# First block of an RWKV and local-attention kernel: elementwise work moved from GpSimd to VectorE, numerator in two tile groups, rotary tables made in the loop's block

### What is the reference?

```python
# first layer (RWKV), all rows of a sequence of 1024 x 128
h = layer_norm(x, ln1_w, ln1_b); hh = time_shift(h)
xk, xv, xr = (h * m + hh * (1 - m) for m in (att_tmk, att_tmv, att_tmr))
k, v, sr = xk @ Wk.T, xv @ Wv.T, sigmoid(xr @ Wr.T)
# wkv, per channel, step by step (w = -exp(time_decay), u = time_first)
ww = u + kt;  qq = maximum(pp, ww);  e1 = exp(pp - qq);  e2 = exp(ww - qq)
y = (e1 * aa + e2 * vt) / (e1 * bb + e2)
ww2 = pp + w; qq2 = maximum(ww2, kt); e1b = exp(ww2 - qq2); e2b = exp(kt - qq2)
aa, bb, pp = e1b * aa + e2b * vt, e1b * bb + e2b, qq2
x = x + (sr * y) @ Wo.T
h = layer_norm(x, ln2_w, ln2_b); hh = time_shift(h)
kk = square(relu(xk @ Wkey.T))          # 512 wide
x = x + sigmoid(xr @ Wrec.T) * (kk @ Wval.T)
x = _layernorm(x0 + x)
# then 6 layers: qkv = shift_tokens(x) @ Wqkv, 16 heads of 64, q and k l2-normalised and
# rotated (cos, sin and a scale per position), windows of 32 with one look back, @ Wo, + x;
# then layer norm, @ W1, a * gelu(gate), @ W2, + x;  at the end _layernorm(x0 + that)
```

### What does the change do?

In the first block these go from GpSimd to VectorE: the second half of both subtractions ahead of the exponentials, the products `e2bv` and `e2v`, the sum `xsum`, and the three low parts, each set at a place in VectorE's order. The numerator (`num`, `num2`, `y`) stays on GpSimd, in two groups of columns, and VectorE receives the first group before it takes the second reciprocal. ScalarE rounds the third part of the weights behind its last sigmoid. GpSimd makes the first layer's four tables in the loop's block, two before its memsets and two behind them, with a semaphore for the first two. The diff, without the declarations:

```diff
 
-        def low_part(pool, layer, n):
-            pool.wait_ge(w_high, 3 * layer + n + 1)
-            nc.gpsimd.tensor_tensor(w_lo[:, layer % 2, third(n)].bitcast(F32R), w_whole[:, (3 * layer + n) % 2],
-                                    w_hi[:, layer % 2, third(n)], ALU.subtract).then_inc(w_split, 1)
+        def low_part(eng, ops, layer, n):
+            eng.wait_ge(w_high, 3 * layer + n + 1)
+            ops.tensor_tensor(w_lo[:, layer % 2, third(n)].bitcast(F32R), w_whole[:, (3 * layer + n) % 2],
+                              w_hi[:, layer % 2, third(n)], ALU.subtract).then_inc(w_split, 1)
 
...
                 "mix_k", "mix_v", "mix_r", "proj_k", "proj_v", "proj_r", "k", "v", "sr", "decay", "negdecay", "pp_pre",
-                "pp_kept", "pp", "dec_a", "dec_b", "dec", "qq", "out_a", "out_b", "outw", "bb", "e2bv", "aa", "e2v", "den",
+                "pp_kept", "pp", "dec_a", "dec", "qq", "out_a", "outw", "bb", "e2bv", "aa", "e2v", "den",
                 "num", "den2", "num2", "rden", "y", "rwkv", "wo", "x1", "norm2", "tr2",
...
 
-                    pool.wait_ge(R["pp_pre"], 1)
-                    nc.gpsimd.tensor_tensor(dec[:, 1, 0:PRE], k_[:, 0:PRE], pre_pp[:, 1:PRE + 1], ALU.subtract)
-                    pool.wait_ge(R["pp"], 1)
-                    nc.gpsimd.tensor_tensor(dec[:, 1, main], k_[:, main], pp[:, 1:MAIN + 1], ALU.subtract).then_inc(R["dec_b"], 1)
-                    pool.wait_ge(R["qq"], 1)
-                    nc.gpsimd.tensor_tensor(outw[:, 0, :], pp[:, 0:MAIN], qq[:], ALU.subtract).then_inc(R["out_b"], 1)
-                    pool.wait_ge(R["dec"], 1)
-                    pool.wait_ge(R["v"], 2)
-                    nc.gpsimd.tensor_tensor(e2bv[:], dec[:, 1, :], v_, ALU.mult).then_inc(R["e2bv"], 1)
                     pool.wait_ge(R["outw"], 1)
-                    nc.gpsimd.tensor_tensor(e2v[:], outw[:, 1, :], v_[:, main], ALU.mult).then_inc(R["e2v"], 1)
-
+                    pool.wait_ge(R["sr"], 1)
                     pool.wait_ge(R["aa"], 1)
-                    nc.gpsimd.tensor_tensor(num[:], outw[:, 0, :], aa[:, main], ALU.mult).then_inc(R["num"], 1)
-                    pool.wait_ge(R["num"], 1)
-                    pool.wait_ge(R["e2v"], 1)
-                    nc.gpsimd.tensor_tensor(num[:], num[:], e2v[:], ALU.add).then_inc(R["num2"], 1)
-                    pool.wait_ge(R["num2"], 1)
-                    pool.wait_ge(R["sr"], 1)
-                    nc.gpsimd.tensor_tensor(num[:], num[:], sr[:], ALU.mult).then_inc(R["y"], 1)
-
-                    low_part(pool, 0, 0)
                     for q, group in enumerate(GROUPS):
-                        tiles = tiles_of(group)
-                        rstd_of(pool, mv[:, tiles], ve[:, tiles], rstd[:, tiles], len(group), R["aggr"], R["var"], R["rstd"], q + 3)
-
-                    nc.gpsimd.tensor_tensor(xsum[:], x1r[:], x_main, ALU.add).then_inc(R["sum_a"], 1)
+                        cols = cols_of(group)
+                        after = slice(PRE + cols.start, PRE + cols.stop)
+                        nc.gpsimd.tensor_tensor(num[:, cols], outw[:, 0, cols], aa[:, after], ALU.mult).then_inc(R["num"], 1)
+                        pool.wait_ge(R["num"], q + 1)
+                        pool.wait_ge(R["e2v"], 1)
+                        nc.gpsimd.tensor_tensor(num[:, cols], num[:, cols], e2v[:, cols], ALU.add).then_inc(R["num2"], 1)
+                        pool.wait_ge(R["num2"], q + 1)
+                        nc.gpsimd.tensor_tensor(num[:, cols], num[:, cols], sr[:, cols], ALU.mult).then_inc(R["y"], 1)
+
+                    for n in (3, 5):
+                        for q, group in enumerate(GROUPS):
+                            tiles = tiles_of(group)
+                            rstd_of(pool, mv[:, tiles], ve[:, tiles], rstd[:, tiles], len(group), R["aggr"], R["var"], R["rstd"], q + n)
                     pool.wait_ge(const_loaded, 2 * 16)
-                    for n in (1, 2):
-                        low_part(pool, 0, n)
                     pool.wait_ge(qk_loaded, 16)
-                    for n in range(4):
-                        i = scale_table(nc.gpsimd, 0, n)
-                    i.then_inc(tab_ready, 1)
-                    for q, group in enumerate(GROUPS):
-                        tiles = tiles_of(group)
-                        rstd_of(pool, mv[:, tiles], ve[:, tiles], rstd[:, tiles], len(group), R["aggr"], R["var"], R["rstd"], q + 5)
 
...
                     act.wait_ge(R["dec_a"], 1)
-                    act.wait_ge(R["dec_b"], 1)
                     nc.scalar.activation(dec, dec, ACT.Exp).then_inc(R["dec"], 1)
                     act.wait_ge(R["out_a"], 1)
-                    act.wait_ge(R["out_b"], 1)
                     nc.scalar.activation(outw, outw, ACT.Exp).then_inc(R["outw"], 1)
...
                     i.then_inc(R["sr"], 1)
-                    for n in range(3):
+                    for n in range(2):
                         high_part(act, 0, n)
...
                         nc.scalar.activation(sg[:, tiles_of(group), :], in_bank(q, group), ACT.Sigmoid).then_inc(R["sig"], 1)
+                    high_part(act, 0, 2)
 
...
                                                    ALU.add, ALU.subtract)
+                    nc.vector.tensor_tensor(dec[:, 1, 0:PRE], k_[:, 0:PRE], pre_pp[:, 1:PRE + 1], ALU.subtract)
                     dve.wait_ge(R["pp_kept"], 1)
...
                     dve.wait_ge(R["pp"], 1)
-                    nc.vector.scalar_tensor_tensor(dec[:, 0, main], pp[:, 0:MAIN], w, pp[:, 1:MAIN + 1], ALU.add, ALU.subtract)\
-                        .then_inc(R["dec_a"], 1)
+                    nc.vector.scalar_tensor_tensor(dec[:, 0, main], pp[:, 0:MAIN], w, pp[:, 1:MAIN + 1], ALU.add, ALU.subtract)
+                    nc.vector.tensor_tensor(dec[:, 1, main], k_[:, main], pp[:, 1:MAIN + 1], ALU.subtract).then_inc(R["dec_a"], 1)
                     nc.vector.scalar_tensor_tensor(qq[:], k_[:, main], u, pp[:, 0:MAIN], ALU.add, ALU.max).then_inc(R["qq"], 1)
                     dve.wait_ge(R["qq"], 1)
-                    nc.vector.scalar_tensor_tensor(outw[:, 1, :], k_[:, main], u, qq[:], ALU.add, ALU.subtract)\
-                        .then_inc(R["out_a"], 1)
+                    nc.vector.scalar_tensor_tensor(outw[:, 1, :], k_[:, main], u, qq[:], ALU.add, ALU.subtract)
+                    nc.vector.tensor_tensor(outw[:, 0, :], pp[:, 0:MAIN], qq[:], ALU.subtract).then_inc(R["out_a"], 1)
 
...
                     nc.vector.tensor_tensor(qq[:], outw[:, 0, :], bb[:, main], ALU.mult).then_inc(R["den"], 1)
+                    dve.wait_ge(R["v"], 2)
+                    nc.vector.tensor_tensor(e2bv[:], dec[:, 1, :], v_, ALU.mult).then_inc(R["e2bv"], 1)
+                    dve.wait_ge(R["den"], 1)
+                    nc.vector.tensor_tensor(qq[:], qq[:], outw[:, 1, :], ALU.add).then_inc(R["den2"], 1)
                     dve.wait_ge(R["e2bv"], 1)
...
                                                  ALU.mult, ALU.add).then_inc(R["aa"], 1)
-                    dve.wait_ge(R["den"], 1)
-                    nc.vector.tensor_tensor(qq[:], qq[:], outw[:, 1, :], ALU.add).then_inc(R["den2"], 1)
+                    nc.vector.tensor_tensor(e2v[:], outw[:, 1, :], v_[:, main], ALU.mult).then_inc(R["e2v"], 1)
                     dve.wait_ge(R["den2"], 1)
...
                         dve.wait_ge(R["rden"], q + 1)
+                        dve.wait_ge(R["y"], q + 1)
                         nc.vector.tensor_tensor(num[:, cols], num[:, cols], qq[:, cols], ALU.mult).then_inc(R["rwkv"], 1)
...
                     reciprocal(0)
+                    receive(0)
                     reciprocal(1)
-                    dve.wait_ge(R["y"], 1)
-                    receive(0)
 
...
                         normalise(hn, x1r, group, R["rstd"], q + 3, R["norm2"])
+                    low_part(dve, nc.vector, 0, 0)
                     for q, group in enumerate(GROUPS):
...
                                                            ALU.mult, ALU.add).then_inc(s, 1)
+                    low_part(dve, nc.vector, 0, 1)
                     for q, group in enumerate(GROUPS):
...
 
+                    nc.vector.tensor_tensor(xsum[:], x1r[:], x_main, ALU.add).then_inc(R["sum_a"], 1)
+                    low_part(dve, nc.vector, 0, 2)
                     dve.wait_ge(R["sum_a"], 1)
...
 
+                for n in range(2):
+                    i = scale_table(nc.gpsimd, 0, n)
+                i.then_inc(tab_first, 1)
                 nc.gpsimd.memset(x1[0:1, 0, 2, :], 0.0)
...
                 nc.gpsimd.memset(v_win[:, :, 0], 0.0).then_inc(halo_zero, 1)
+                for n in range(2, 4):
+                    i = scale_table(nc.gpsimd, 0, n)
+                i.then_inc(tab_ready, 1)
 
...
                     if tile(s) and layer(s) + 1 < DEPTH and s % NT >= 2:
-                        low_part(pool, layer(s) + 1, s % NT - 2)
+                        low_part(pool, nc.gpsimd, layer(s) + 1, s % NT - 2)
```

(5 more changed lines are left out.)

### Where does the old version spend its time?

One profiled execution on the slowest core, in us unless ns is written; L12 is line 12 of the kernel. 1 busy time (PEld: TensorE's weight loads), 2 busy tenths in 40 slices (PEclk: granted clock), 3 DMA queues, 4 the chain that ended last, 5 costly groups with the idle time before them and its releaser, 6 DMA issues.

```text
span 660.3 us, 26114 instructions; the slowest of 8 cores (656.0 to 660.3 us)
## 1 busy us (share of the span) xinstructions
PE 581.0 (88%) x10715; PEld 459.5 (70%) x10721; DVE 526.7 (80%) x1095; ACT 504.1 (76%) x1121; POOL 486.4 (74%) x309
## 2 busy tenths in 40 slices
PE   3226578899999999999999999999999999999873
PEld 1015356577888887777787888877776878887672
DVE  6987567988888888888888889888896888888533
ACT  2512258789899988999899999889996998888710
POOL 2665379887888887788987888877887777877201
PEclk9757777999999999999999999999998999999976
DMA  7300322421423342333523224243335122222200
GB/s 188 95 32 1 108 66 79 107 52 40 113 75 94 91 114 70 98 100 99 137 60 100 80 75 127 68 102 83 90 94 135 49 58 51 54 60 69 72 8 14
DMA packets 42020, 52.96 MB, mean 80 GB/s; under 512 B 11312, under 2 KB 23472, under 8 KB 41904
## 3 DMA queue, kind: packets, MB, share of 16 engines
q1 hardware_dynamic: 40656, 50.64, 28.8%
q10 hardware_dynamic: 1248, 0.66, 0.5%
HBM read 19.30 MB, written 0.33 MB: 30 GB/s over the span
## 4 chain that ended last, share of the span: by engine, by line
PE 73%; POOL 7%; DVE 3%; issue 3%; ACT 2%; DMA 1%; POOLq 0%; DVEq 0%; ACTq 0%
PE bank L1036 18%; PE bank L1093 18%; PE bank L1141 8%; PE bank L1153 8%; PE sim L1130 6%; PE bank L1071 6%; PE bank L1169 3%; POOL rn L738 2%; POOL rot_k L681 1%; POOL rot_k L677 1%; PE bank L1148 1%; POOL rot_k L748 1%; PE sim L1118 1%; PE bank L1178 1%; PE bank L1177 1%
## 5 line engine op out<-in xcount | busy, mean ns | idle before, releaser
L738 POOL TENSOR_TENSOR rn<-ss,neghalf 128x16 f32<-128x16 f32 x60 | 174.2, 2904 | 38.1 <-DVE ss L879 36.5
L836 ACT ACTIVATE prob<-sim,off,qsc 128x64 f32<-128x64 f32 x480 | 145.5, 442 | 1.0 <-DVE off L903 0.7
L677 POOL TENSOR_TENSOR rot_k<-k_tok,tab 128x1024 f32<-128x1024 f32 x30 | 71.1, 2371 | 54.0 <-DVE k_tok L889 54.0
L877 DVE TENSOR_REDUCE ss<-sq 128x16 f32<-128x1024 f32 x60 | 73.2, 1220 | 29.2 <-ACT sq L800 26.4
L1093 PE MATMUL bank<-w_hi,xs_hi 128*128 128x512 f32 x180 | 86.7, 482 | 8.4 <-DVE rot_q L681 4.6
L681 POOL TENSOR_TENSOR rot_k<-k_tok,tab 128x512 f32<-128x512 f32 x60 | 75.4, 1280 | 0.0
L1093 PE MATMUL bank<-w_hi,xs_lo 128*128 128x512 f32 x180 | 74.5, 414 | 0.0
L1093 PE MATMUL bank<-w_lo,xs_hi 128*128 128x512 f32 x180 | 73.0, 406 | 0.0
L748 POOL TENSOR_TENSOR rot_k<-rot_k 128x1024 f32<-128x1024 f32 x30 | 70.9, 2364 | 2.4
L1036 PE MATMUL bank<-turn_sb,rot_q 128*128 128x128 f32 x480 | 66.1, 284 | 0.7 <-DVE oT L924 0.6
L1141 PE MATMUL bank<-wo_sb,oT 128*128 128x128 f32 x480 | 62.2, 283 | 0.3 <-issue 0.3
(11 more groups left out here) (153 smaller groups left out, 1331.8 us busy)
## 6 DMA issues: line engine op xcount, KB each, us to landing
v_win<-v_tok SPq DMA_DIRECT2D x180, 128.0 KB, 2.8
w_whole<-wqkv SPq DMA_DIRECT2D x18, 512.0 KB, 4.5
v_win<-v_tok SPq DMA_DIRECT2D x108, 64.0 KB, 2.0
wo_sb<-wo SPq DMA_DIRECT2D x6, 512.0 KB, 5.6
w_sb<-w SPq DMA_DIRECT2D x6, 384.0 KB, 5.9
w_sb<-w2b SPq DMA_DIRECT2D x6, 192.0 KB, 5.8
x<-x SPq DMA_DIRECT2D x30, 31.8 KB
qk_sb<-qk_rows SPq DMA_DIRECT2D x6, 128.0 KB, 4.8
```

Of the source, the lines that this page charges most:

```text
L677: eng.tensor_tensor(heads(dst[:, 0, :]), heads(src), tab[:, b, n, t, :].unsqueeze(1).to_broadcast([P, m, DH]), ALU.mult)
L738: nc.gpsimd.tensor_tensor(rn[:, w, :], ss[:, w, :], neghalf[:], ALU.pow).then_inc(rn_ready[w], 1)
L836: i = nc.scalar.activation(prob[:, h, :], sim[:, h % 2, (h // 2) * KEYS:(h // 2 + 1) * KEYS], ACT.Exp, bias=off[:, h:h + 1], scale=qsc[:, ...
L877: nc.vector.tensor_reduce(ss[:, w, :], heads(sq[:]), AX, ALU.add).then_inc(ss_ready[w], 1)
```

### How fast was the old version?

| what | us |
|---|---|
| median of 3 runs (lowest, highest) | 662.87 (661.05, 663.3) |
| profiled execution: time, span of its slowest core | 662.15, 660.3 |
| busy over the span: PE, DVE, POOL, ACT | 581.0, 526.7, 486.4, 504.1 |
| first block: receive(0) is read by the first `Wo` matmul (L517) at | 42.12 |
| first block: first key matmul (L530) at | 55.39 |
| first block: VectorE gates the first values (L483) at | 65.68 |
| loop's block: GpSimd's first memset (L750) at | 71.93 |
| loop's block: GpSimd's memsets (L750 to L752) end at | 73.21 |
| loop's block: GpSimd's first rn (L738) at, idle before it | 78.90, 5.69 |
| chain that ended last over the span: PE, POOL | 73%, 7% |

### What was expected?

VectorE was taken to carry the first block's chain and TensorE to bound the loop, which shifts with it. The 10 us saved up to the key matmul gave 662.9 - 10 = 652.9 us, range 650.0 to 656.5.

### Faster or slower?

Run time went down by 1.3%.

The changed kernel took 653.98 us (median of 4 runs, 651.08 to 655.09), the kernel before in the same session 663.09 us: ratio 0.9867, 95% interval 0.9836 to 0.9898. The forecast was 652.9 us with a range of 650.0 to 656.5. The span of a core, as the median of the eight, fell from 658.1 to 648.2 us; the slowest core's from 660.3 to 652.1.

What follows compares the result with a forecast made beforehand.

Steps and rivals of the forecast that it cites:

- The long rows are GpSimd's doing: First block: VectorE rows are long because GpSimd runs beside them; bb scan 4.43 us against 2.28 for aa alone.
- The way to a slower kernel: Long rows not GpSimd's doing, VectorE's 8.5 us on top, some 4 in line: 667 us; chance of slower 0.02.
- VectorE's added work, estimated at 8.5 us: First block: plain sums given to VectorE, near 3.6, 3.8 and 1.3 us by kind, much of it before waits.
- The aa scan ends 2 us earlier: First block: bb scan 2.2 us less, subtractions 0.8 less, e2bv and e2v 2.0 more; aa ends near 32 us.
- The numerator's end 6 us earlier: First block: numerator in groups, first receive no longer behind all of it; end from 42.0 to near 36.2 us.
- Normalising and difference 3.4 and 2.2 us less, low part 1.2 us in line: key matmul at 45.2: Second layer norm, first block: without GpSimd, 10 us in all at the key matmul, 55.39 to about 45.2.
- The tables cost 0 to 0.5 us in the loop's block: Loop's block: tables (4.44 us) and memsets end near 5.8 us in, before GpSimd's first rn; cost 0 to 0.5.
- From the key matmul to the block's end nothing changes: Rest of the first block after the key matmul: the chain stays as it was, change of zero.

### Why was the prediction right, and where a step missed?

The main cause, outright: GpSimd's elementwise instructions held VectorE's instructions still in the first block, where VectorE carries the chain. With GpSimd given 14.1 us of spare work in the changed kernel, read by nobody (the change had taken 18.8 us from it), the time rose from 653.98 to 660.99 us and the first block grew by 8.2 of the 10.2 us that the change had taken from it. The five normalisings took 4.81 us before, 1.56 after, 4.20 with the spare work. The order of the work is a small part: with the numerator back in one piece and the first receive back behind both reciprocals, the chain up to the key matmul took 0.9 us more, of 10.1.

What the chip shows of it: of the two instructions one stood still until the other was all but over. One 128-column normalising, 0.31 us in the changed kernel, took 2.38 us beside a GpSimd subtraction of 1024 columns that had started 0.05 us before it and ended 0.09 us before it. This agrees with the Trainium skill, page "SBUF — State Buffer", section "Who interferes with whom": VectorE and GpSimd share a pair of ports as an exclusive lock, and whoever issues first keeps it for its whole instruction. By that section, VectorE needs the pair for copies and tensor_scalar in their two-port mode, and its read side for operations with two inputs in SBUF. The traces agree in which operations were held: the normalising is a tensor_scalar, and the scan, sums and products take two inputs in SBUF. In two things the traces go their own way. The recorded start doesn't tell which one is held when the two are within 0.1 us: in the kernel before, a VectorE operation that started 0.05 us ahead of a GpSimd subtraction took 2.04 us and not 0.88. And not every GpSimd instruction holds: two of the normalisings ran in 0.34 us each within GpSimd's rstd instruction of 2 columns, 0.70 us long, in both kernels.

Point by point:

- *The long rows are GpSimd's doing.* Right, and it was the step that all hung on. Scan 4.43 to 2.28 us, normalisings 4.81 to 1.56, difference 2.71 to 0.55. The way to a slower kernel (667 us, if the long rows had another cause) is ruled out by these rows and by the spare work, which brought them back.
- *VectorE's added work, estimated at 8.5 us.* Right: 0.55 for 384 columns, 0.80 to 0.82 for each of four of 640, 1.22 for each of four of 1024, 8.7 us in all, which is also what the prediction's own terms add up to (3.6, 3.8 and 1.3). Its busy time fell by 7.7 us all the same, since before it had been counted busy while it stood still.
- *The aa scan ends 2 us earlier.* The terms named for it (scan 2.2 less, subtractions 0.8 less, two products in line 2.0 more) add up to 1.0 and not 2, so its nearness was in part luck. It ended 3.1 us earlier (34.03 to 30.96); 0.6 of this was there already when the running maximum began (18.74 and 18.11), so the step is worth near 2.4. The terms measured: scan 2.15 less; what lies between the running maximum's end and the scan 1.1 less, two subtractions more included; the first denominator product 1.91 to 0.83 us, also held before and not named; the product e2bv 1.1 and the denominator's sum 0.7 in line, the second not named; the product e2v stands behind the scan and costs it nothing.
- *The numerator's end 6 us earlier.* The first Wo matmul, which reads it, came 6.1 us earlier on the median core. From the aa scan's end to that matmul it took 8.09 us before and 4.85 after. The prediction named the grouping, the earlier receive and the low part without prices of their own. With the numerator in one piece and the receive late, the stretch took 6.04 us: so the first two are worth 1.2 us here and 0.9 at the key matmul, and the receive that no low part holds up the other 2.05. The first receive is still held by 0.4 us in the changed kernel, by the second group's first product on GpSimd (0.99 us for 384 columns, where 0.55 is usual).
- *Normalising and difference 3.4 and 2.2 us less, low part 1.2 us in line: key matmul at 45.2.* Measured 3.25 and 2.16 less, low part 1.22, key matmul at 44.62; counted from the running maximum it came 10.1 us earlier, as the 10 forecast.
- *The tables cost 0 to 0.5 us in the loop's block.* GpSimd's first rn stands 7.09 us behind the block's first matmul, before 6.93 (median core 7.09 and 7.01), and GpSimd still idles 2.56 us before it. The estimate that the tables end 5.8 us after the block's start was too high, at 4.5: a table took 1.11 us in the first block, as it too was held, and 0.86 in the loop's. Put back into the first block they make the chain up to the key matmul 2.5 us longer and the block 2.6; the kernel's time was 655.46 against 653.98 us, which alone isn't clear of the noise.
- *From the key matmul to the block's end nothing changes.* This step missed: the prediction took the stretch as fixed, and it isn't. On the slowest core it took 11.67 us to the first gate after and 10.29 before; medians 11.2 and 10.45. On the slowest core all of it is TensorE's clock, as the windows show (us, busy time of each engine with its number of instructions, granted clock, DMA). Of the kernel before, with the key matmuls beginning at 55.39:

```profile
core 6: us, PE busy (x) PEld busy (x) DVE busy (x) ACT busy (x) POOL busy (x), PEclk, DMA share, GB/s
...
56.00:58.00 2.00, 2.00 (x4) 1.01 (x3) 1.97 (x3) 0.49 (x1) 2.00 (x2) 0.50 0.00 0
58.00:60.00 2.00, 2.00 (x9) 1.27 (x8) 0.77 (x2) 1.14 (x3) 0.09 (x1) 0.85 0.00 0
60.00:62.00 2.00, 2.00 (x13) 1.82 (x12) 1.63 (x1) 1.73 (x5) 0.00 (x0) 1.00 0.00 0
...
64.00:66.00 2.00, 2.00 (x17) 2.00 (x17) 0.32 (x1) 0.00 (x0) 0.00 (x0) 0.82 0.00 0
```

Of the changed kernel, with the key matmuls beginning at 44.62:

```profile
47.00:49.00 2.00, 2.00 (x4) 1.01 (x4) 0.38 (x1) 0.66 (x2) 0.00 (x0) 0.50 0.00 0
49.00:51.00 2.00, 2.00 (x9) 1.47 (x8) 0.37 (x1) 0.81 (x2) 0.00 (x0) 0.58 0.00 0
51.00:53.00 2.00, 2.00 (x13) 1.79 (x13) 1.39 (x1) 1.72 (x5) 0.00 (x0) 1.00 0.00 0
```

  The clock is at half (1.2 of 2.4 GHz) when the key matmuls begin in both. Before it rises some 3 us into them, after some 6 us. The first group has eight key matmuls of 384 columns. After, all eight run at half clock; before, the first four and most of the fifth. The second four, before and after:

```profile
58.08 1.73 PE L530 MATMUL bank<-r_mixed,wkey_sb 128*128 128x384 f32 x4
```

```profile
47.30 2.77 PE L520 MATMUL bank<-r_mixed,wkey_sb 128*128 128x384 f32 x4
```

  From the first group's first key matmul to the second group's it took 4.92 us before and 6.31 after, 1.39 us more: that is the whole difference. But the same spread is there among the cores of either kernel. In the kernel before, the clock rose within 3.5 us of the first key matmul on four cores (stretch 9.9 to 10.3 us) and 4.3 to 5.9 us behind it on four (10.6 to 11.5); in the changed kernel within 3.3 us on three (10.2 to 10.4) and 5.1 to 6.1 us behind on five (11.2 to 11.7). The slowest core had an early rise before and a late one after. Why it comes early or late, and whether the change has a part in it, wasn't tried and stays open.
- On most cores a smaller part of that miss is VectorE's own queue. Before, VectorE idled 1.80 us before the first gate, waiting for the value matmuls. Now `xsum` and the third low part fill that time: the low part starts at 55.16, takes 1.22 us, and the gate starts at 56.29 with no idle before it. It starts 0.34 us behind the end of the last of the 24 value matmuls that it needs, where it was 0.14 before, so the queue costs 0.2 us there. On the slowest core this doesn't show: before, the granted clock had fallen to 0.82 between 64 and 66 us and stretched the value matmuls, so that from the first of them to the gate it took 3.2 us in both kernels.
- *The whole.* 10 us were forecast and 9.1 measured. The block gave 10.2 us on the median core and 9.4 us on the slowest; the loop took as long as before on the median core, and 1.2 us longer on the slowest (588.4 and 589.6 us).

### What carries over to other kernels?

On a chain that VectorE carries, look in the trace for rows that are longer than rows of the same shape elsewhere, and for a GpSimd elementwise instruction whose end comes just before theirs: the excess is bought back by moving the work to VectorE (1.22 us for 1024 columns, 2.34 on GpSimd), or, for work that isn't urgent, by a wait that lets it start when VectorE's chain is elsewhere. Such a wait alone, in the kernel before, brought the key matmul 4.8 us forward but the kernel only to 659.41 us, since the work then met VectorE's squares. The price of such a meeting is set by the length of the GpSimd instruction, not of VectorE's (2.38 us for an operation of 0.31), so large GpSimd instructions beside many small VectorE ones should be the worst case. VectorE's busy time can fall when it is given more work, so its share of the span is no measure of the room it has. Where the clock of TensorE may change within a stretch, don't take the stretch as fixed: here it took 9.9 to 11.7 us on cores that ran the same matmuls.

### What did the runs show of the hardware that was not expected?

- Holding goes both ways and in turns: a GpSimd product of 640 columns took 3.51 us beside a scan, a sum of 640 columns 1.53; a table of 320 columns 0.86 us in the loop's block, 1.11 in the first block before, and 5.82 / 4 = 1.46 beside the squares and the first gate.
- The reciprocals were not held. They ran beside GpSimd's numerator in both kernels: 384 columns in 2.55 us each time, 256 columns in 1.69 and 1.74, while the GpSimd instructions beside them had other lengths. By the Trainium skill, page "SBUF — State Buffer", section "Who interferes with whom", a VectorE operation with at most one SBUF input outside the two-port modes doesn't contend; the trace agrees.
- A low part of 1024 columns on VectorE took 1.21 us though GpSimd had five spare products queued about it: it started 0.08 us ahead of the next of them (48.55 and 48.63), and the difference behind it paid, with 2.24 us for 0.55. Which instruction is held goes by which comes first, but the recorded starts don't resolve this within 0.1 us: on another core a normalising that started 0.08 us ahead of a spare product was itself held (2.05 us), and in the kernel before two VectorE operations of 0.88 and 0.89 us that started 0.05 us ahead of GpSimd subtractions took 2.04 and 2.27.
- GpSimd's rstd instruction of 2 columns (0.70 us) held nothing: two normalisings ran within it in 0.34 us each. How small a GpSimd operation must be for this wasn't tried.
